# A transformer block on one core: the last batch's feed-forward in halves, row sums in a bank of their own, squares of a pair added by GpSimd, more identity products

## The chip, the cores and the metric

The kernel runs on one NeuronCore of a Trainium2 chip. The metric is the device time of one execution in microseconds. Five engines work beside each other and meet only at semaphores: TensorE (PE; its weight loads are listed as PEld), VectorE (DVE), ScalarE (ACT), GpSimd (POOL) and SyncE (SP), which issues most DMAs. PSUM has eight banks of 128 x 512 fp32 words.

## The reference

Input x has 8 batches of 128 tokens with 256 features. In short:

```
h  = x @ W.T + LoRA(x, adapter of the batch)          # conditioning
z  = h @ W_in.T -> x_t, z_t, b_t, c_t, a              # 32 heads, P = N = 64
state[t] = state[t-1] * exp(-exp(a)) + x_t b_t ; y = state c_t + x_t * D
x1 = x + LayerNorm(y * silu(z_t)) @ W_out.T           # 2048 -> 256, gamma, beta
q, k, v = x1 @ Wq, Wk, Wv ; rms-norm and rotation of q, k
k, v are written to a paged cache; attention reads a window of 128 keys there
a  = softmax(q k / 16) v @ Wo
f  = bitlinear(gelu(bitlinear(a, w1)), w2)            # 256 -> 1024 -> 256
out = x1 + f
```

bitlinear rounds the weights to -1, 0, 1 and each row of its input to 8 bits by the row's largest magnitude.

## The kernel before

Every engine has its own program, written out by hand; the order in each is fixed, and waits on semaphores tie them together. Three stages:

**Mixer** (to about 297 us). The recurrence is computed as masked products over 8 groups of 4 heads and, in each, over 4 pairs of batches. `y_T` holds the gated output, and VectorE adds its squares group by group into `sqs[:, pair, 0:512]` (`squares_added`, L1017): for each pair 256 columns of one 128-row tile and 256 of the other. GpSimd beside it scales W_out and sums its rows (L550, L556).

**Projection** (about 296 to 372 us). TensorE runs, for each batch n, `project(n, 0, 10)`, `square_sum(n)` (L1555: two products of `sqs` with a column of ones, one for each half of 256 columns), the turn of x1 of batch n-1 (`turned`, L1564), `project(n, 10, 16)` (L1545) and the products for q, k, v of n-1 (`qkv`, L1583, three parts; the third waits for the low part of x1, L1211). VectorE starts with the angles of the rotation (L1089 to L1114), the low part of the weights (L1216), then `normed(0)` (L1070 to L1085), which writes x1, and the rotations (L1119, L1125). ScalarE's sine waits for the angles, its deviation (L728) for the sine. GpSimd adds the constant row to x (`shifted`, L565), then gathers cache rows (L569) and multiplies q and k by sine and cosine (L592). Between projection and attention TensorE multiplies an identity (`awake`, L1631): four products of 512 columns, each behind a mean square of the last four batches, and four of 256 behind VectorE's masks (L1313). Then `keys(0)` (L1651) waits for the gathers of batch 0 (L612).

**Attention and feed-forward** (from about 379 us). Eight turns of a pipeline over the batches: scores (L1665), masked maxima on VectorE (L1283), exponentials on ScalarE (L818), turns of the probabilities (L1699) and their copies (L835), products with the values (`weighted`, L1750), output projection (L1707), quantisation (L1298 to L1308), the first feed-forward product (`hidden`, L1718), Gelu (L862), its quantisation, turn (`rounded`, L1732), turning out (L839, L1355), second product (`ffn_output`, L1766), and `finished` (L1370). `weighted` multiplies the probabilities first with the values, then with ones for the row sums, both into bank 7; VectorE's `weights_out` (L1325 to L1333) waits for both, turns and inverts the sums and multiplies. After the eighth turn the last batches drain: attention_out(7), ffn_output(5), ffn_input(7), hidden(7), rounded(6), ffn_output(6), rounded(7), ffn_output(7).

## Time and profile before

| | us |
|---|---|
| median of 3 runs | 476.71 |
| lowest, highest | 475.68, 477.58 |
| the profiled execution's own time | 477.43 |
| its span | 475.6 |
| TensorE busy | 448.4 (94%) |
| VectorE busy | 344.6 (72%) |
| ScalarE busy | 240.1 (50%) |
| GpSimd busy | 133.0 (28%) |

The span goes from the first instruction to the last; the time of the execution has 1.83 us around it. Busy time is time in which at least one instruction of the engine was at work. The profile gives for each stretch also the clock that TensorE was granted, as a share of 2.4 GHz. A timeline row says when a group of instructions started, how long it took in all, and in brackets how long the engine stood before it and what ended that.

### The profile page before, as it was taken

To read this page: it belongs to the slowest core of one execution; us is meant where nothing else is said; L and a number is where in the kernel's file an instruction comes from. 1 tells how busy PE (TensorE), PEld (TensorE's weight loads), DVE (VectorE), ACT (ScalarE), POOL (GpSimd) and SP (SyncE) were. 2 spreads that over 40 slices of the span, in tenths; PEclk is the share of its full clock that TensorE was granted. 3 is DMA by queue.
4 is the path that set the end of the run, shared out by engine and by line. 5 is a ranking of instruction groups with operands and counts; after the bars stand their busy time and mean duration, and the time that the engine had idled before them with its cause. 6 is when DMAs were issued, how large, how long until landed. Compare 5 with 4: busy or idle time off the path is not lost.

```text
span 475.6 us, 9606 instructions
## 1 busy us (share of the span) xinstructions
PE 448.4 (94%) x3498; PEld 365.6 (77%) x3498; DVE 344.6 (72%) x719; ACT 240.1 (50%) x448; POOL 133.0 (28%) x146
## 2 busy tenths in 40 slices
PE   6999999999999999999999999999999898888874
PEld 2579889889889889789789798888898465565552
DVE  1598794986976867958949947855555667899866
ACT  1353454454544634635544625333154368999972
POOL 1775522503403303303304000335421485000000
PEclk9999999999999999999999999999999879999999
DMA  6667324313523522433431100801100101000000
GB/s 224 252 142 220 103 87 88 111 72 82 132 74 75 116 88 60 127 96 70 132 85 61 31 1 1 327 30 56 45 11 24 46 28 54 1 12 25 13 12 33
DMA packets 27050, 38.63 MB, mean 81 GB/s; under 512 B 3013, under 2 KB 22985, under 8 KB 26640
## 3 DMA queue, kind: packets, MB, share of 16 engines
q1 hardware_dynamic: 25616, 35.98, 26.0%
q0 software_dynamic: 1408, 2.33, 1.8%
q8 instruction: 14, 0.23, 0.2%
q14 instruction: 12, 0.10, 0.1%
HBM read 36.96 MB, written 2.23 MB: 82 GB/s over the span
## 4 chain that ended last, share of the span: by engine, by line
PE 82%; ACT 9%; DVE 3%; issue 3%; DMA 1%; SPq 1%; POOL 0%; DVEq 0%; ACTq 0%
PE bank L1545 12%; PE bank L1464 7%; PE bank L1444 7%; PE bank L1512 7%; PE bank L1446 6%; PE bank L1447 6%; PE bank L1479 5%; PE bank L1493 3%; PE bank L1491 3%; PE bank L1492 3%; PE bank L1480 3%; PE bank L1481 3%; PE bank L1503 3%; ACT nwt L818 3%; PE bank L1699 2%
## 5 line engine op out<-in xcount | busy, mean ns | idle before, releaser
L968 DVE TENSOR_TENSOR_SCAN dec<-dec,con 128x1024 f32<-128x1024 f32 x32 | 76.0, 2379 | 0.9 <-DMA dec<-dec_scratch 0.9
L649 ACT COPY bcT<-bank 128x512 f32<-128x512 f32 x64 | 37.5, 586 | 48.8 <-PE bank L1447 48.7
L1545 PE MATMUL bank<-woutT,y_T 128*128 128x257 f32 x256 | 58.0, 380 | 0.0
L686 ACT ACTIVATE sz<-bank 128x512 f32<-128x512 f32 x32 | 19.1, 598 | 73.9 <-PE bank L1481 70.5
L994 DVE TENSOR_TENSOR gT<-bank,dec 128x512 f32<-128x512 f32 x64 | 40.8, 679 | 20.9 <-PE bank L1464 20.6
L1545 PEld LDWEIGHTS bank<-woutT,y_T 128*128 128x128 f32 x256 | 47.9, 190 | 6.4
L1444 PE MATMUL bank<-h0hi,wbc_hi 128*128 128x512 f32 x128 | 52.4, 410 | 0.0
L1446 PE MATMUL bank<-h0lo,wbc_hi 128*128 128x512 f32 x128 | 50.0, 391 | 0.0
L1447 PE MATMUL bank<-h0hi,wbc_lo 128*128 128x512 f32 x128 | 50.0, 390 | 0.0
L1006 DVE TENSOR_TENSOR ysum<-bank,xd 128x512 f32<-128x512 f32 x32 | 22.1, 689 | 32.9 <-PE bank L1512 22.8
L550 POOL TENSOR_SCALAR woutT<-woutT,gam 128x256 f32<-128x256 f32 x16 | 14.8, 924 | 103.7 <-PE bank L1512 103.7
L1479 PE MATMUL bank<-h0hi,wxz_hi 128*128 128x256 f32 x128 | 39.5, 308 | 0.0
L1464 PE MATMUL bank<-bcT 64*128 64x128 f32 x512 | 37.2, 285 | 0.0
L1492 PE MATMUL bank<-wxz_lo,h0hi 128*128 128x256 f32 x128 | 36.2, 283 | 0.0
L1491 PE MATMUL bank<-wxz_hi,h0hi 128*128 128x256 f32 x128 | 36.2, 283 | 0.0
L1493 PE MATMUL bank<-wxz_hi,h0lo 128*128 128x256 f32 x128 | 36.2, 283 | 0.0
L1464 PEld LDWEIGHTS bank<-bcT 64*128 64x128 f32 x512 | 31.1, 187 | 6.6 <-issue 5.6
L1481 PE MATMUL bank<-h0hi,wxz_lo 128*128 128x256 f32 x128 | 36.1, 282 | 0.0
L1480 PE MATMUL bank<-h0lo,wxz_hi 128*128 128x256 f32 x128 | 36.1, 282 | 0.0
L1512 PE MATMUL bank<-gT,x_sb 128*64 128x128 f32 x512 | 35.0, 279 | 0.1
L1512 PEld LDWEIGHTS bank<-gT,x_sb 128*64 128x64 f32 x512 | 27.3, 136 | 5.5 <-issue 5.2
L1444 PEld LDWEIGHTS bank<-h0hi,wbc_hi 128*128 128x128 f32 x128 | 24.0, 187 | 9.5 <-ACT bcT L649 2.7
(254 smaller groups left out, 1004.5 us busy)
## 6 DMA issues: line engine op xcount, KB each, us to landing
dec<-dec_scratch SPq DMA_DIRECT2D x32, 512.0 KB, 5.3
wbc<-in_wbc SPq DMA_DIRECT2D x8, 512.0 KB, 6.3
wxz<-in_wxz SPq DMA_DIRECT2D x8, 512.0 KB, 3.5
woutT<-in_woutT SPq DMA_DIRECT2D x1, 2080.0 KB, 11.8
nwt<-in_w SPq DMA_DIRECT2D x2, 1024.0 KB, 8.8
x<-in_x SPq DMA_DIRECT2D x2, 512.0 KB, 4.8
newkv_scratch<-kvrow SPq DMA_DIRECT2D x8, 128.0 KB, 1.7
out_x<-y_T SPq DMA_DIRECT2D x8, 128.0 KB, 1.7
```

Of the source, the lines that this page charges most:

```text
L968: nc.vector.tensor_tensor_scan(of, of, eye, 0.0, ALU.mult, ALU.add).then_inc(s_scan, 1)
L1444: nc.tensor.matmul(bank[:, u % 2, :], wbc_hi[:, k, ms], h0hi[:, k, sl], start=k == 0, stop=False)
L1446: nc.tensor.matmul(bank[:, u % 2, :], wbc_hi[:, k, ms], h0lo[:, k, sl], start=False, stop=False)
L1447: last = nc.tensor.matmul(bank[:, u % 2, :], wbc_lo[:, k, ms], h0hi[:, k, sl], start=False, stop=k == KD - 1)
L1464: last = nc.tensor.matmul(bank[:, 2 + 2 * s + e, b * PT + i * T:b * PT + (i + 1) * T], bcT[rows, i, ts], bcT[rows, 2 + i, ts], start=True, ...
L1479: nc.tensor.matmul(to, wxz_hi[:, k, zs], h0hi[:, k, pair], start=k == 0, stop=False)
L1480: nc.tensor.matmul(to, wxz_hi[:, k, zs], h0lo[:, k, pair], start=False, stop=False)
L1491: nc.tensor.matmul(to, h0hi[:, k, ts], wxz_hi[:, k, 0:GW], start=k == 0, stop=False)
L1492: nc.tensor.matmul(to, h0hi[:, k, ts], wxz_lo[:, k, 0:GW], start=False, stop=False)
L1493: last = nc.tensor.matmul(to, h0lo[:, k, ts], wxz_hi[:, k, 0:GW], start=False, stop=k == KD - 1)
L1512: last = nc.tensor.matmul(bank[e * HP:(e + 1) * HP, 6, i * PT + b * T:i * PT + (b + 1) * T], x_sb[:, s, b * GW + h * HP:b * GW + (h + 1) * ...
L1545: last = nc.tensor.matmul(bank[:, 4 + n % 2, 0:DM + 1], y_T[:, c, n * T:(n + 1) * T], woutT[:, c, 0:DM + 1], start=c == 0, stop=c == FT - 1)
```

## The change

Four edits.

- Squares: GpSimd adds the two halves of each pair's squares (`squares_merged`): pairs 0 and 1 ahead of `shifted(0)`, pairs 2 and 3 behind it. `square_sum` is then one product, behind the new semaphore `s_sqm`.
- Identity products: one of 512 columns ahead of the four, one of 256 behind the last, and two of 256 into bank 5: after `keys(0)`, and after `keys(1)`.
- Row sums of the last batch go to bank 2, and for it `weighted` does them before the values; VectorE takes up the sums at the new semaphore `s_sum` and waits for the values only before its multiplication.
- The last batch's feed-forward in halves of 512 columns: Gelu, maximum, scaling, turn and turning out; ScalarE turns out the first half (bank 4), VectorE the second (bank 0). `rounded_half(7, ...)` stands between two halves of ffn_output(6). The maximum of hidden(6) is taken before attention_quantised(7), the rest of its quantisation after.

```diff
@@ -301,6 +301,7 @@
         amax = sb("amax", [P, 2, B])
+        ahalf = sb("ahalf", [P, 2])
         qscale = sb("qscale", [P, 2, B])
...
@@ -345,9 +346,9 @@
-        def turned_bank(m):
-
-            return bank[:, 4 if m == B - 1 else 0, :]
+        def sums_bank(n):
+            return bank[:, 2, 0:2 * T] if n == B - 1 else bank[:, 7, 2 * T:4 * T]
...
@@ -570,7 +571,16 @@
+            def squares_merged(p):
+                pool.wait_ge(s_sqs, NG * NP + p + 1)
+                nc.gpsimd.tensor_tensor(sqs[:, p, 0:PT], sqs[:, p, 0:PT], sqs[:, p, PT:2 * PT], ALU.add).then_inc(s_sqm, 1)
+            squares_merged(0)
+            squares_merged(1)
             shifted(0)
+            squares_merged(2)
+            squares_merged(3)
...
@@ -858,14 +868,23 @@
                         act.wait_ge(s_gq, m - 1)
-                    act.wait_ge(s_h, m + 1)
-                    nc.scalar.activation(hid[:, m % 2, :], bank[:, 5:7, :].rearrange("p a n -> p (a n)"),
-                                         ACT.Gelu, scale=back[:, 0, m:m + 1]).then_inc(s_gelu, 1)
+                    if m < B - 1:
+                        act.wait_ge(s_h, m + 1)
+                        nc.scalar.activation(hid[:, m % 2, :], bank[:, 5:7, :].rearrange("p a n -> p (a n)"),
+                                             ACT.Gelu, scale=back[:, 0, m:m + 1]).then_inc(s_gelu, 1)
+                    else:
+                        for c in range(2):
+                            act.wait_ge(s_h, m + 1 + c)
+                            nc.scalar.activation(hid[:, m % 2, c * 512:(c + 1) * 512], bank[:, 5 + c, :],
+                                                 ACT.Gelu, scale=back[:, 0, m:m + 1]).then_inc(s_gelu, 1)
                 if n + 1 < B:
                     exps(n + 1)
             act.wait_ge(s_gt, B - 1)
             act.wait_ge(s_f, B - 3)
             high_halves(B - 2)
+            act.wait_ge(s_gt, B)
+            act.wait_ge(s_f, B - 2)
+            nc.scalar.activation(gqT[:, 1, 0:512], bank[:, 4, 0:256].bitcast(F16), ACT.Identity, bias=magic[:, 2:3]).then_inc(s_gte, 1)
...
@@ -1319,10 +1338,10 @@
-                dve.wait_ge(s_pv, m + 1)
+                dve.wait_ge(s_sum, m + 1)
                 if m:
                     dve.wait_ge(s_o, m)
-                nc.vector.transpose(tsum, bank[:, 7, 2 * T:4 * T]).then_inc(s_dve, 1)
+                nc.vector.transpose(tsum, sums_bank(m)).then_inc(s_dve, 1)
                 dve.wait_ge(s_dve, step.next())
...
@@ -1330,6 +1349,7 @@
                     dve.wait_ge(s_ao, m - 1)
+                dve.wait_ge(s_pv, m + 1)
                 nc.vector.tensor_tensor(oT[:, m % 2, :, :].rearrange("p e n -> p (e n)"), bank[:, 7, 0:2 * T], rsum,
...
@@ -1347,12 +1367,52 @@
+            def scale_made(which, n):
+                dve.wait_ge(s_dve, step.now())
+                nc.vector.tensor_scalar(amax[:, which, n:n + 1], amax[:, which, n:n + 1], Q_EPS, 1.0 / 127.0, ALU.max,
+                                        ALU.mult).then_inc(s_dve, 1)
+                dve.wait_ge(s_dve, step.next())
+                nc.vector.reciprocal(qscale[:, which, n:n + 1], amax[:, which, n:n + 1]).then_inc(s_dve, 1)
+                step.next()
+                nc.vector.tensor_tensor(back[:, which, n:n + 1], amax[:, which, n:n + 1], irms[:, which:which + 1],
+                                        ALU.mult).then_inc(s_dve, 1)
+                dve.wait_ge(s_dve, step.next())
+            def hidden_maximum(m):
+                dve.wait_ge(s_gelu, m + 1)
+                nc.vector.tensor_reduce(amax[:, 1, m:m + 1], hid[:, m % 2, :], AX.X, ALU.max, apply_absolute_value=True).then_inc(s_dve, 1)
+                step.next()
+            def hidden_scaled(m):
+                scale_made(1, m)
+                dve.wait_ge(s_gt, m - 1)
+                nc.vector.tensor_scalar(gq[m % 2], hid[:, m % 2, :], qscale[:, 1, m:m + 1], WORD_MAGIC, ALU.mult, ALU.add).then_inc(s_gq, 1)
+            def hidden_halves(m):
+                for c in range(2):
+                    dve.wait_ge(s_gelu, m + 1 + c)
+                    nc.vector.tensor_reduce(ahalf[:, c:c + 1], hid[:, m % 2, c * 512:(c + 1) * 512], AX.X, ALU.max,
+                                            apply_absolute_value=True).then_inc(s_half, 1)
+                dve.wait_ge(s_half, 2)
+                nc.vector.tensor_tensor(amax[:, 1, m:m + 1], ahalf[:, 0:1], ahalf[:, 1:2], ALU.max).then_inc(s_dve, 1)
+                step.next()
+                scale_made(1, m)
+                dve.wait_ge(s_gt, m - 1)
+                for c in range(2):
+                    sl = slice(c * 512, (c + 1) * 512)
+                    nc.vector.tensor_scalar(gq[m % 2][:, sl], hid[:, m % 2, sl], qscale[:, 1, m:m + 1], WORD_MAGIC,
+                                            ALU.mult, ALU.add).then_inc(s_gq, 1)
             def turned_out(m):
                 dve.wait_ge(s_gt, m + 1)
                 if m >= 2:
                     dve.wait_ge(s_f, m - 1)
-                nc.vector.tensor_scalar(gqT[:, m % 2, :], turned_bank(m).bitcast(F16), HALF_MAGIC, None, ALU.subtract).then_inc(s_gte, 1)
+                nc.vector.tensor_scalar(gqT[:, m % 2, :], bank[:, 0, :].bitcast(F16), HALF_MAGIC, None, ALU.subtract).then_inc(s_gte, 1)
...
@@ -1389,12 +1449,15 @@
                 weights_out(n)
+            hidden_maximum(B - 2)
             attention_quantised(B - 1)
-            hidden_quantised(B - 2)
+            hidden_scaled(B - 2)
             finished(B - 3)
-            hidden_quantised(B - 1)
+            hidden_halves(B - 1)
+            dve.wait_ge(s_gt, B + 1)
+            dve.wait_ge(s_f, B - 2)
+            nc.vector.tensor_scalar(gqT[:, 1, 512:1024], bank[:, 0, 0:256].bitcast(F16), HALF_MAGIC, None, ALU.subtract).then_inc(s_gtl, 1)
             finished(B - 2)
-            turned_out(B - 1)
             finished(B - 1)
...
@@ -1549,11 +1612,9 @@
-                pe.wait_ge(s_sqs, NG * NP + n // 2 + 1)
-                for i in range(2):
-                    at = i * PT + n % 2 * T
-                    last = nc.tensor.matmul(bank[:, n % 2 * 3, 0:1], sqs[:, n // 2, at:at + T], ones[:, 0:1], start=i == 0, stop=i == 1)
-                last.then_inc(s_ss, 1)
+                pe.wait_ge(s_sqm, n // 2 + 1)
+                nc.tensor.matmul(bank[:, n % 2 * 3, 0:1], sqs[:, n // 2, n % 2 * T:(n % 2 + 1) * T], ones[:, 0:1],
+                                 start=True, stop=True).then_inc(s_ss, 1)
...
@@ -1626,16 +1687,18 @@
-            def awake(cols):
-
-                nc.tensor.matmul(bank[:, 0, 0:cols], ident, con[:, 0:cols], start=True, stop=True)
-
+            def awake(cols, at=0):
+                nc.tensor.matmul(bank[:, at, 0:cols], ident, con[:, 0:cols], start=True, stop=True)
+            awake(512)
             for m in range(QL, B):
                 pe.wait_ge(s_qmsq, m - QL + 1)
                 awake(512)
             for n in (1, 3, 5, 7):
                 pe.wait_ge(s_mask, n)
                 awake(256)
+            awake(256)
...
@@ -1671,8 +1734,11 @@
             keys(0)
+            pe.wait_ge(s_qqn, 2)
+            awake(256, 5)
             scores(0)
             keys(1)
+            awake(256, 5)
             pe.wait_ge(s_wo_in, 16)
...
@@ -1717,20 +1783,28 @@
                                                 start=k == 0, stop=k == KD - 1)
-                last.then_inc(s_h, 1)
+                    if c or m == B - 1:
+                        last.then_inc(s_h, 1)
             def rounded(m):
                 pe.wait_ge(s_gq, m + 1)
-                if m < B - 1:
-                    pe.wait_ge(s_kte, min(m + 4, B))
-                    if m:
-                        pe.wait_ge(s_gte, m)
-                else:
-                    pe.wait_ge(s_max, 8 * B)
+                pe.wait_ge(s_kte, min(m + 4, B))
+                if m:
+                    pe.wait_ge(s_gte, m)
                 for c in range(FFT):
-                    last = nc.tensor.transpose(turned_bank(m)[:, c * 64:(c + 1) * 64].bitcast(F16),
+                    last = nc.tensor.transpose(bank[:, 0, :][:, c * 64:(c + 1) * 64].bitcast(F16),
                                                low_half(gq[m % 2], c), ident16[:])
+                last.then_inc(s_gt, 1)
+            def rounded_half(m, half):
+                pe.wait_ge(s_gq, m + 1 + half)
+                pe.wait_ge(s_max, 8 * B)
+                pe.wait_ge(s_gte, m)
+                for c in range(FFT // 2):
+                    last = nc.tensor.transpose(bank[:, 4 - 4 * half, c * 64:(c + 1) * 64].bitcast(F16),
+                                               low_half(gq[m % 2], half * FFT // 2 + c), ident16[:])
                 last.then_inc(s_gt, 1)
...
@@ -1742,18 +1816,21 @@
                     pe.wait_ge(s_fin, min(n - 2, B - 3))
-                for to in range(2):
+                if n == B - 1:
+                    pe.wait_ge(s_max, 8 * B)
+                for to in range(2) if n < B - 1 else (1, 0):
                     for hf, v in enumerate((kv_old, kv_new)):
                         for g in range(AG):
                             rows = slice(g * HD, (g + 1) * HD)
                             of = v[:, n, P + g * HD:P + (g + 1) * HD] if to == 0 else ones[:, 0:HD]
+                            into = sums_bank(n)[rows] if to else bank[rows, 7, 0:2 * T]
                             last = nc.tensor.matmul(
-                                bank[rows, 7, to * 2 * T:(to + 1) * 2 * T].rearrange("p (e t) -> p e t", e=2), of,
+                                into.rearrange("p (e t) -> p e t", e=2), of,
                                 tr[:, n % 2, g * 512:(g + 1) * 512].rearrange("p (e f t) -> p f e t", e=2, f=2)[:, hf],
                                 start=hf == 0, stop=hf == 1)
-                last.then_inc(s_pv, 1)
-
-            def ffn_output(m):
+                    last.then_inc((s_pv, s_sum)[to], 1)
+            def ffn_output(m, c0=0, c1=FFT):
...
@@ -1762,10 +1839,13 @@
                     pe.wait_ge(s_max, 8 * B)
-                for c in range(FFT):
+                for c in range(c0, c1):
+                    if m == B - 1 and c == FFT // 2:
+                        pe.wait_ge(s_gtl, 1)
                     last = nc.tensor.matmul(output_bank(m), gqT[:, m % 2, c * P:(c + 1) * P], w2q[:, c, :],
                                             start=c == 0, stop=c == FFT - 1)
-                last.then_inc(s_f, 1)
+                if c1 == FFT:
+                    last.then_inc(s_f, 1)
...
@@ -1795,8 +1875,10 @@
             rounded(B - 2)
-            ffn_output(B - 2)
-            rounded(B - 1)
+            ffn_output(B - 2, 0, FFT // 2)
+            rounded_half(B - 1, 0)
+            rounded_half(B - 1, 1)
+            ffn_output(B - 2, FFT // 2, FFT)
             ffn_output(B - 1)
 

...
```

## Rows read from the trace of the kernel before

**Rows 1.** Busy time by stretch: length, each engine's busy us, granted clock, DMA share, GB/s.

```profile
312.00:364.00 52.00, 52.00 (x266) 45.80 (x265) 27.70 (x99) 19.72 (x39) 20.95 (x27) 1.00 0.10 29
445.00:455.00 10.00, 7.25 (x76) 5.00 (x75) 9.13 (x35) 9.61 (x18) 0.00 (x0) 1.00 0.04 14
```

**Rows 2.** The same view, single microseconds of the gap after the projection.

```profile
372.00:373.00 1.00, 0.83 (x2) 0.37 (x3) 0.93 (x5) 0.81 (x4) 0.00 (x0) 0.73 0.38 131
375.00:376.00 1.00, 1.00 (x2) 0.33 (x1) 0.81 (x4) 0.98 (x2) 0.69 (x2) 0.56 0.06 11
382.00:383.00 1.00, 0.82 (x3) 0.52 (x4) 0.96 (x8) 0.00 (x0) 0.89 (x1) 0.85 0.00 0
```

**Rows 3.** Timeline of the projection: start, us, engine, line, operation, count, idle before.

```profile
335.23 0.63 PEld L1555 LDWEIGHTS bank<-ones,sqs 128*128 128x128 f32 x4
...
335.69 0.29 PEld L1564 LDWEIGHTS bank<-con,x 128*128 128x128 f32 x2
...
308.62 0.29 PEld L1564 LDWEIGHTS bank<-con,x 128*128 128x128 f32 x2
...
309.81 0.19 DVE L1119 TENSOR_SCALAR nrow<-nrow 128x64 f32<-128x64 f32 x1 [1.90 <-DMA nrow<-in_nrow]
...
311.85 0.42 DVE L1211 TENSOR_TENSOR x1l<-bank,x1h 128x256 fp32r<-128x256 f32 x1
```

**Rows 4.** Timeline of VectorE and GpSimd: in the mixer, then around the angles.

```profile
255.28 1.29 POOL L556 TENSOR_TENSOR wsr<-wsr,woutT 128x256 f32<-128x256 f32 x1
...
255.89 1.23 DVE L1017 TENSOR_TENSOR sqs<-sqs,ysq 128x512 f32<-128x512 f32 x1
...
297.32 1.47 DVE L1017 TENSOR_TENSOR sqs<-sqs,ysq 128x512 f32<-128x512 f32 x2
...
301.53 2.52 DVE L1111 TENSOR_SCALAR rbuf<-rbuf 128x128 f32<-128x128 f32 x2
...
301.57 2.40 POOL L565 TENSOR_TENSOR x<-x,rows 128x1024 f32<-128x1024 f32 x1 [39.45 <-DMA x<-in_x]
...
304.08 0.36 DVE L1114 TENSOR_SCALAR rbuf<-rbuf 128x256 f32<-128x256 f32 x1
...
307.43 0.48 DVE L1085 SCALAR_TENSOR_TENSOR x<-bank,rstd,x 128x256 f32<-128x256 f32 x1
```

**Rows 5.** Timeline of TensorE and GpSimd: the gap, and one stop in the attention.

```profile
372.17 7.12 PE L1631 MATMUL bank<-con 128*128 128x512 f32 x16 [1.81 <-DVE msq L1163]
...
375.55 1.00 POOL L612 DMA_INDIRECT kv_new<-newkv_scratch,wini  x1 [0.30 <-issue]
...
377.40 1.49 PEld L1631 LDWEIGHTS bank<-con 128*128 128x128 f32 x7 [0.24 <-issue]
...
378.91 0.14 PEld L1651 LDWEIGHTS bank<-con,kv_old 128*128 128x128 f32 x1
...
382.18 4.24 PE L1665 MATMUL bank<-kq 32*128 32x256 f32 x16 [0.69 <-DVE mx L1283]
...
453.43 1.03 PE L1766 MATMUL bank<-sqs,y_T 128*128 128x256 bf16 x8 [1.80 <-issue]
```

**Rows 6.** Timeline of the last batch, all engines.

```profile
457.20 1.19 ACT L835 COPY y_T<-bank 128x512 f32<-128x512 f32 x2 [0.32 <-PE bank L1699]
...
459.33 1.05 PE L1750 MATMUL bank<-y_T,ones 128*32 128x256 f32 x16
...
461.45 1.11 ACT L862 ACTIVATE y_T<-bank,back 128x1024 f32<-128x1024 f32 x1 [1.54 <-PE bank L1718]
...
463.30 0.42 DVE L1298 TENSOR_REDUCE amax<-bank 128x1 f32<-128x256 f32 x1 [1.22 <-PE bank L1707]
...
467.87 1.22 DVE L1298 TENSOR_REDUCE amax<-y_T 128x1 f32<-128x1024 f32 x1 [0.44 <-ACT y_T L862]
...
469.57 0.75 DVE L1308 TENSOR_SCALAR y_T<-y_T,qscale 128x1024 f32<-128x1024 f32 x1
...
472.88 0.48 DVE L1370 SCALAR_TENSOR_TENSOR y_T<-bank,back,x 128x256 f32<-128x256 f32 x1 [1.14 <-PE bank L1766]
```

More of the change, by code:

```diff
@@ L197, in build @@
         s_ang, s_sin = sems("ang sin")
-        s_ysq, s_sqs, s_ss, s_var, s_std = sems("ysq sqs ss var std")
+        s_ysq, s_sqs, s_sqm, s_ss, s_var, s_std = sems("ysq sqs sqm ss var std")
         s_wout, s_x1, s_x1t, s_x1e, s_x1l, s_wqh, s_wql = sems("wout x1 x1t x1e x1l wqh wql")
@@ L209, in build @@
         s_kt, s_kte, s_sc, s_max, s_nb, s_exp = sems("kt kte sc max nb exp")
-        s_pt, s_pte, s_pv, s_o = sems("pt pte pv o")
+        s_pt, s_pte, s_sum, s_pv, s_o = sems("pt pte sum pv o")
         s_ao, s_xq, s_xt, s_xte = sems("ao xq xt xte")
-        s_h, s_gelu, s_gq, s_gt, s_gte, s_f, s_fin = sems("h gelu gq gt gte f fin")
+        s_h, s_gelu, s_half, s_gq, s_gt, s_gte, s_gtl, s_f, s_fin = sems("h gelu half gq gt gte gtl f fin")
         s_out = [sem("s_out0"), sem("s_out1")]
@@ L837, in high_halves @@
             def high_halves(m):
-                nc.scalar.activation(gqT[:, m % 2, :], turned_bank(m).bitcast(F16), ACT.Identity, bias=magic[:, 2:3]).then_inc(s_gte, 1)
+                nc.scalar.activation(gqT[:, m % 2, :], bank[:, 0, :].bitcast(F16), ACT.Identity, bias=magic[:, 2:3]).then_inc(s_gte, 1)
             nc.scalar.activation(std[:, 0:1], ones[:, 0:1], ACT.Exp)
```

## The prediction

> **What bounds the kernel now.** I read first the busy time by stage. From 312 to 364 us (LayerNorm's output projection, all eight batches) TensorE is busy for 52.00 of 52.00 us at a granted clock of 1.00 [rows 1]: what shortens its queue there shortens the kernel. Then the same view in single microseconds after the projection: the clock is 0.73 in the microsecond from 372, 0.56 in that from 375, 0.85 in that from 382 [rows 2]. It has two levels, 2.4 and 1.2 GHz, so 0.73 is a fall at 372.46, 0.56 a rise at 375.88, and a second stretch at 1.2 GHz starts at 382.70. Last the timeline, where three places matter: the start of the projection, where TensorE is tied to VectorE; the gap between projection and attention; the last batch's tail, one chain through all engines, in which TensorE is mostly idle.
>
> **Squares: what goes.** Each batch's sum of squares is four passes with a weight load each. From the first of them to the next operation's weight load is 335.69 - 335.23 = 0.46 us, 0.115 us a pass [rows 3]. Two passes go: 0.23 us a batch, 1.84 us in all. But the low part of x1 of batch 0 ends at 311.85 + 0.42 = 312.27, where TensorE is due for its products at its own pace; VectorE can't be earlier there by much, since it waits with the rotations for a transfer that lands at 309.81 [rows 3]. So what batches 0 and 1 save is lost in that wait, and 6 x 0.23 = 1.38 us remain.
>
> **Squares: what comes.** Four adds of 128x256 on GpSimd. Rows 4 show what such an add does beside VectorE: GpSimd's add, started at 255.28 beside a two-input product of VectorE, takes 1.29 us; VectorE's next add, started at 255.89, takes 1.23 us where those at 297.32 take 1.47 / 2 = 0.74. They take turns, and while one has the memory the other's instruction stands. What is left of GpSimd's add once VectorE's product is over is 255.28 + 1.29 - 255.89 = 0.68: alone it takes about 0.7 us. A one-input instruction is held too: the pair at 301.53 took 2.52 us, beside GpSimd's add of x and its row (301.57, 2.40 us) [rows 4].
> The Trainium skill, GPSIMD Engine Reference, section 1 (Specifications), says that GpSimd shares its SBUF interfaces with VectorE and contends with two-input instructions and with one-input ones in a two-port mode. It speaks against this change, and the trace agrees with it: 2.52 us for two instructions of 128x128.
> Now in order. GpSimd may start once the last gated output is written, about 297.4 (VectorE's last two square additions stand from 297.32). Adds 0 and 1 then take turns with VectorE's last square addition and the first angle instruction, and hold VectorE by about 0.45 and 0.65 us: 1.1 us. At 301.57, when x lands and GpSimd's long add asks for the memory, VectorE has not finished as before all but two 128x128 instructions: two more of some 0.4 us are left (the nearest of this shape, at 304.08, takes 0.36). These stand until the long add ends at 303.97, and adds 2 and 3, which follow it at once, take turns with them: 2 x 0.46 (two instructions with their gaps) + 0.2 (a third, 128x128) + 2 x 0.7 = 2.5 us more. The angles' last instruction, at 304.08 before, comes 2.5 us later; behind it stand ScalarE's sine, its table load and the deviation of batch 0, so x1 of batch 0, ended at 307.43 + 0.48 = 307.91, ends near 310.4 [rows 4]. TensorE's turn of x1, at 308.62 before [rows 3], starts at 310.5: 1.9 us later, in a stretch where TensorE bounds. The gathers behind adds 2 and 3 on GpSimd come 1.5 us later and aren't needed before the attention; SyncE passes its wait for the last square addition, ahead of the load of w2, 0.45 us later at most, with earlier loads still in the queue: both free.
> Bounds: nothing, if VectorE's held instructions still end before TensorE asks (there are 0.7 us of room), and 3.6 us, if the stop also makes the clock fall (below). I take 1.9: each hold in the sum has a row. Net: +1.9 - 1.38 = **+0.5 us**. This edit costs more than it saves.
>
> **The gap.** TensorE stops for 1.81 us before the identity products, which then run from 372.17 for 7.12 us [rows 5], 3.4 of them at 1.2 GHz. At 2.4 GHz a pass of 256 columns takes 1.49 / 7 = 0.213 us [rows 5], a product of 256 columns two of them, 0.43, one of 512 columns 0.85. The new first product (512) fills 0.85 of the 1.81 us and leaves a stop of 0.96. If the clock then stays, the queue (one of 512 started when the last mean square is ready, four and then the new one of 256) ends near 378.4 in place of 378.91. The keys it gates can't be earlier: GpSimd issues batch 0's last gather at 375.55, and with some 2.7 us to its landing that is 378.3. Gain 0.5 to 0.6. If the clock falls all the same, the new product at the end costs 0.43 us and gives nothing. The two products of 256 columns in bank 5 stand one while ScalarE copies the keys, one after keys(1), where TensorE waits anyway; at 2.4 GHz they are free.
> The second stretch at 1.2 GHz holds the scores of batch 1, 4.24 us from 382.18 [rows 5]. At 2.4 GHz they, the first turns of the probabilities and ScalarE's four copies (two take 1.19 us [rows 6]) would let the second batch's exponentials start 2.2 us earlier than before, the 0.6 included. Bounds: -2.2 and +0.4. Between 382 and 386 TensorE mostly waits for VectorE's maxima, and the new products stand ahead of it with 0.86 us of work only; the nearest row is that of before, and in it the clock falls. So I take the first fall as avoided and the second not: **-0.6 us**.
>
> **The tail.** Weighted values of the last batch: the ones' products now come first. They take 1.05 us at 459.33, after an equal half [rows 6]; the sums are ready at 459.5 in place of 460.38, and VectorE's turn of them and the output projection move by the same 0.88 us. VectorE's new wait for the values' products (now last, over at 460.4) stands before the multiplication, due at 460.8: free. There this gain is lost: VectorE now has the maximum of hidden(6) ahead of attention's quantisation. It waits for ScalarE's Gelu (461.45 + 1.11 = 462.56) and takes 1.21 us, so that the attention's maximum, at 463.30 before, starts at 463.77: **0.47 us later**. From here in halves: ffn_input at 465.2, hidden(7) at 466.05, first Gelu half at 466.72 (two of four products are 0.43 us less), second half over at 467.9 by the copies' pace; before, the whole Gelu was over just ahead of the maximum at 467.87. The maximum of the second half (1.22 / 2) ends near 468.6 in place of 469.09, the extra maximum of two costs 0.19, the scaling starts at 469.28 in place of 469.57. Then halves overlap: scaling 0.45 (0.75 for the whole), four turns 0.4, ScalarE's half 0.6 beside VectorE's half, and the output products start at 470.9; the other half of batch 6's output (0.5 us) lies between. Before, from the scaling's start to the last instruction were 472.88 - 469.57 = 3.31 us; now 2.75 from 469.28. The last instruction starts at 472.0: **-0.85 us**. Bounds: -1.4 (if Gelu halves cost exactly half) and +0.3 (if each new half pays its fixed part on the chain: about 0.2 us in Gelu, turning out and scaling, and 0.5 of order). The finished rows of batch 6 now come at about 471.3, behind VectorE's half; their transfer still leaves before the last.
> The Trainium skill, ScalarE: Activation LUTs, section "What ACT_TABLE_LOAD costs", gives 280 ns + 0.833 ns an element with a pointer operand, back-to-back ones overlapping by 93 ns; by that two halves would take 1.32 us, an estimate from the page, against 1.11 for the whole in the row, and the tail would gain 0.65.
>
> **Sum.** The profiled execution took 477.43 us for a span of 475.6. 477.43 + 0.5 - 0.6 - 0.85 = 476.5. The median of the runs is 0.72 below it, and the runs lie 1.9 us apart; part of that is likely how long the clock was low in the gap, which the -0.6 already takes. I give half of it: **476.1 us**, 0.1% below the median.
>
> **Rivals.** (a) *The clock falls in the new stop.* TensorE would now stand for 2.2 us among fp32 products, longer than the 1.81 us after which it fell. But a stop of 1.80 us that ends at 453.43 [rows 5] did not make it fall: 1.00 from 445 to 455 [rows 1]. The price is known: 3.4 us at half rate in a stretch bound by TensorE, 1.7 us: 476.1 + 1.7 = 477.8, slower than before. It is decided in the single stop ahead of batch 0's turn of x1, and only if adds 2 and 3 both get their turn there. Chance 0.25.
> (b) *The adds find their room.* If VectorE gets its angle instructions in between, x1 of batch 0 is in time and the saved passes are all that is left: 476.1 - 1.9 = 474.2, with the wait of batches 0 and 1 gone too 473.8. For it: GpSimd has stood idle when x lands at 301.57 [rows 4], so adds 0 and 1 don't delay it; against: the 2.52 us row. Chance 0.27.
> (c) *The clock holds through the whole gap* with the stop at the projection as forecast: another 1.6 us, 474.5. Chance 0.12.
> (d) *The identity products hold nothing* and only lengthen the queue: +0.43 in place of -0.6, 477.1. Chance 0.06.
>
> **Numbers.** The forecast has 0.30, with a range of its own of 475.2 to 477.3. Over 0.5% (2.4 us, about what a measurement of this kernel tells from no change) means below 474.3 or above 479.1. Faster: half of (b), where the gap gives anything more, half of (c), and both together: 0.30. Slower: (a) with the gap's loss: 0.05. The rest, 0.65, is no change. Range for 8 in 10: 473.4 (b with a part of c) to 478.4 (a with a gap that gives nothing).
>
> **What would show it.** In the timeline of VectorE: two or more of VectorE's instructions from 298 to 307 stretched by 0.7 us or more beside GpSimd's adds, and batch 0's turn of x1 on TensorE about 1.9 us after the end of the first ten passes of batch 1. If that stop is under 0.5 us, (b) holds and this step was wrong. Clock under 1.00 between 308 and 316: (a). In the gap, 1.00 from 372 to 379 and under 1.00 after 382 as forecast. In the tail, the attention's maximum 0.5 us later against the last copy of probabilities, and the end 0.85 us nearer to it. The prediction is wrong if the end of the projection, from the last gate, is not 0.5 us later within 0.5.

## The result, and the profile after

| | before | after |
|---|---|---|
| median, us | 477.3 (13 runs, 475.68 to 478.17) | 476.12 (13 runs, 474.17 to 477.99) |
| profiled execution, us | 477.43 | 474.31 |
| its span, us | 475.6 | 472.5 |

The ratio is 0.9973, 95% interval [0.9961, 0.9985]: 1.2 us faster by the medians, 0.27%, less than the 0.5% that counts as a change here. The forecast was 476.1. The profiled execution gained 3.1 us, and the difference between 3.1 and 1.2 is the first thing to explain. Of the changed kernel, first the page's busy times and its row of the granted clock:

```profile
span 472.5 us, 9606 instructions
PE 445.5 (94%) x3490; PEld 362.0 (77%) x3490; DVE 346.5 (73%) x722; ACT 240.9 (51%) x450; POOL 137.2 (29%) x150
PEclk9999999999999999999999999999999999999999
```

In the kernel before that last row had an 8 and a 7 in the slices from 369 to 392 us. The busy time by stretch (columns as in [rows 1]), at the start of the projection, in the two parts of the gap and in the last batch:

```profile
308.00:316.00 8.00, 6.72 (x34) 5.79 (x33) 5.92 (x24) 1.83 (x6) 0.74 (x1) 1.00 0.31 116
372.00:382.00 10.00, 9.17 (x42) 4.59 (x42) 6.63 (x30) 3.61 (x10) 6.71 (x8) 1.00 0.13 41
382.00:392.00 10.00, 8.29 (x85) 5.28 (x86) 7.85 (x39) 9.00 (x21) 8.35 (x11) 1.00 0.12 33
465.00:470.00 5.00, 2.95 (x27) 1.77 (x24) 3.79 (x11) 2.29 (x4) 0.00 (x0) 1.00 0.08 26
```

and the same view of the kernel before:

```profile
372.00:382.00 10.00, 8.86 (x36) 4.73 (x36) 6.04 (x27) 3.61 (x10) 6.80 (x8) 0.83 0.14 41
382.00:392.00 10.00, 9.58 (x64) 6.78 (x68) 6.89 (x39) 7.10 (x16) 7.96 (x9) 0.66 0.11 33
```

A clock of 0.83 over 10 us is 3.4 us at 1.2 GHz, 0.66 is 6.8 us. Both stretches of before [rows 2] are gone from this profile. Where the time went, by markers (each from the one before it, in the two profiles):

| | before | after | difference |
|---|---|---|---|
| last square additions of VectorE start | 297.32 | 297.80 | +0.48 |
| from there to the mean of batch 7 (end of the projection) | 67.00 | 66.65 | -0.35 |
| to the keys of batch 0 | 14.59 | 14.14 | -0.45 |
| to the second batch's exponentials | 12.00 | 9.92 | -2.08 |
| to the end of the last copy of probabilities | 67.48 | 67.49 | +0.01 |
| to the last instruction's start | 14.49 | 13.81 | -0.68 |
| to the end | 2.72 | 2.69 | -0.03 |

The sum is -3.1. Two thirds of it lie in one line, the second stretch at 1.2 GHz. The mixer's +0.48 is not the change's: that marker lies between 297.05 and 298.73 in all profiles of this study.

**The start of the projection.** Timeline of the changed kernel, VectorE, GpSimd and TensorE:

```profile
297.80 1.82 DVE L1036 TENSOR_TENSOR sqs<-sqs,ysq 128x512 f32<-128x512 f32 x2
...
298.02 2.19 POOL L577 TENSOR_TENSOR sqs<-sqs 128x256 f32<-128x256 f32 x2 [35.41 <-DVE y_T L1028]
...
299.55 0.81 DVE L1108 TENSOR_TENSOR rbuf<-pos,con 128x128 f32<-128x128 f32 x1
300.39 0.36 DVE L1112 TENSOR_SCALAR rbuf<-rbuf 128x128 f32<-128x128 f32 x2
...
301.98 0.42 DVE L1125 SCALAR_TENSOR_TENSOR rbuf<-rbuf 128x256 f32<-128x256 f32 x1
301.99 2.63 POOL L566 TENSOR_TENSOR x<-x,rows 128x1024 f32<-128x1024 f32 x1 [1.78 <-DMA x<-in_x]
302.44 2.47 DVE L1127 SCALAR_TENSOR_TENSOR rbuf<-rbuf 128x256 f32<-128x256 f32 x1
...
304.58 1.59 POOL L577 TENSOR_TENSOR sqs<-sqs 128x256 f32<-128x256 f32 x2
304.94 1.31 DVE L1130 TENSOR_SCALAR rbuf<-rbuf 128x128 f32<-128x128 f32 x2
306.29 0.36 DVE L1133 TENSOR_SCALAR rbuf<-rbuf 128x256 f32<-128x256 f32 x1
...
309.64 0.48 DVE L1104 SCALAR_TENSOR_TENSOR x<-bank,rstd,x 128x256 f32<-128x256 f32 x1
310.18 0.44 PE L1625 MATMUL bank<-con,x 128*128 128x128 f32 x2 [1.28 <-DVE x L1104]
```

The two engines take turns as forecast: VectorE's pair takes 1.82 against 1.47 us [rows 4], its first angle instruction 0.81, and L1127, which starts 0.45 us after GpSimd's long add, 2.47 (0.42 in a profile without these adds). TensorE, which before passed here without a stop [rows 3], stands for 1.28 us and waits for VectorE's x1.

**The last batch.** The same timeline, from attention's output on:

```profile
459.06 1.11 ACT L873 ACTIVATE y_T<-bank,back 128x1024 f32<-128x1024 f32 x1 [1.54 <-PE bank L1784]
...
460.20 1.22 DVE L1385 TENSOR_REDUCE amax<-y_T 128x1 f32<-128x1024 f32 x1 [1.39 <-ACT y_T L873]
461.34 0.41 DVE L1317 TENSOR_REDUCE amax<-bank 128x1 f32<-128x256 f32 x1
...
462.77 0.29 PE L1749 MATMUL bank<-ident,y_T 128*128 128x128 f16 x2 [1.90 <-DVE y_T L1327]
...
464.33 1.26 ACT L878 ACTIVATE y_T<-bank,back 128x512 f32<-128x512 f32 x2 [0.76 <-PE bank L1784]
...
466.66 0.61 PE L1845 MATMUL bank<-sqs,y_T 128*128 128x256 bf16 x4 [1.54 <-ACT y_T L849]
467.00 0.88 DVE L1407 TENSOR_SCALAR y_T<-y_T,qscale 128x512 f32<-128x512 f32 x2
...
468.18 1.59 PE L1845 MATMUL bank<-sqs,y_T 128*128 128x256 bf16 x12
...
469.81 0.48 DVE L1430 SCALAR_TENSOR_TENSOR y_T<-bank,back,x 128x256 f32<-128x256 f32 x1 [0.51 <-PE bank L1845]
```

The maximum of hidden(6) (L1385, 1.22 us) stands directly ahead of attention's (L1317), which starts 5.34 us after the last copy of probabilities ended, against 4.91 before [rows 6]. From it to the last instruction it is 8.47 us against 9.58.

**How to count low stretches without a profile.** Every run lists the mean granted clock of its execution. 3.4 us at 1.2 GHz cost 0.5 x 3.4 / 475 = 0.0036 of it, so 0.996, 0.993, 0.989 and 0.986 are one to four such pieces. By this count the kernel before had 1.9 a run (75 runs beside the experiments), the changed one 1.6 in the 13 runs here and 1.8 in all 25. Within each of the changed kernel and its variants a piece is worth 0.77 us (a line fitted through 118 runs); the 75 runs of the kernel before give only 0.35, so the price differs from kernel to kernel. A run without any low stretch (0.999 or 1.0) is one of several outcomes of the changed kernel, 3 of its 25 runs, and the profile caught one; of the 75 runs of the kernel before none is like that. So what the profile gained beyond the medians' 1.2 us is for the most part luck.

### The profile page after: what moved, and what is told of

Its sections match the earlier page's. It is cut to its first block, busy times and chain, and to the rows that moved or that the text cites. A ratio compares the mean times of both kernels' runs of the same rounds, so it can differ in the third digit from the quotient of the medians.

```text
span 472.5 us, 9606 instructions
## 1 busy us (share of the span) xinstructions
PE 445.5 (94%) x3490; PEld 362.0 (77%) x3490; DVE 346.5 (73%) x722; ACT 240.9 (51%) x450; POOL 137.2 (29%) x150
## 4 chain that ended last, share of the span: by engine, by line
PE 79%; ACT 11%; DVE 5%; issue 3%; DMA 1%; POOL 0%; SPq 0%; DVEq 0%; ACTq 0%
PE bank L1608 9%; PE bank L1527 7%; PE bank L1507 7%; PE bank L1575 7%; PE bank L1509 6%; PE bank L1510 6%; PE bank L1542 5%; ACT nwt L828 3%; PE bank L1556 3%; PE bank L1555 3%; PE bank L1554 3%; PE bank L1543 3%; PE bank L1544 3%; PE bank L1566 3%; PE bank L1765 2%
```

## Experiments

Each table gives the median, the ratio to the kernel before with its interval, the pieces of 3.4 us at 1.2 GHz in a run, and four markers of the profile: the end of the projection from the last square additions (before 67.00), the second batch's exponentials from there (26.59), and, from the last copy of probabilities, attention's maximum (4.91) and the last instruction (14.49).

**Each part alone.** Kernel before plus the squares' edits (`sq_only`), plus the identity products (`awake_only`), plus both edits of the last batch (`tail_only`), each as in the diff of the change.

> The kernel before with the squares' edit alone. My theory: GpSimd's adds and VectorE's two-input and angle instructions take turns, x1 of batch 0 comes 1.7 us later and TensorE stands for 1.3 us ahead of its turn (none before); six batches save 0.23 us each behind it: the stretch from VectorE's last square additions to mu of batch 7 is 0.3 to 0.4 us shorter, and the median 0.3 us below the kernel before. Rival (the adds find room, the passes are all that changes): no stop, 1.4 to 1.8 us shorter. Second rival (the stop brings the clock down): a clock under 1.00 between 308 and 316 us and 1.4 us slower.

> The kernel before with the four more identity products alone. My theory: where the clock stays at 2.4 GHz in the gap the first keys come 0.45 us earlier and the second batch's exponentials 2.5 us earlier after mu of batch 7; but it stays only in some executions, so the median gains 0.2 to 0.6 us, and the executions fall into groups 1.7 us apart by stretches of 3.4 us at 1.2 GHz. Rival (the products do what they are put there for in most executions): the median gains 2 us or more. Second rival (they hold nothing): the median loses 0.4 us and the share of slow executions is that of before.

> The kernel before with the last batch's row sums in bank 2 and its feed-forward in halves alone. My theory: from the last copy of the probabilities to the last instruction 13.8 us in place of 14.5, 0.7 us off the median, whatever the clock does; the maximum of attention's output 0.4 us later than before from that copy. Rival (part of the gain in the tail depends on the other edits): less than 0.4 us.

| | median | ratio | pieces | proj. | exps | max. | last |
|---|---|---|---|---|---|---|---|
| sq_only | 476.87 | 0.9988 [0.9979, 0.9997] | 1.7 | 66.62 | 25.15 | 4.90 | 14.48 |
| awake_only | 477.23 | 0.9989 [0.9975, 1.0003] | 1.2 | 67.06 | 26.22 | 4.91 | 14.49 |
| tail_only | 477.27 | 1.0003 [0.9991, 1.0016] | 3.1 | 66.98 | 26.46 | 5.33 | 14.43 |

The runs of before beside them: 477.47, with 1.9 pieces. The squares gain 0.38 us at the projection (0.35 in the first profile of the changed kernel, 0.42 in the second below), and 0.6 in the median. The identity products gain 0.24 in the median, within the interval, but their clock differs clearly: 4 of the 12 runs of `awake_only` have no low stretch (0.999 or 1.0, on average 475.6 us, the other eight 477.6), against none of the 29 runs of before beside them. Over all kernels here such runs are 15 of 59 with the four products and none of 134 without them or with only two. The last batch's edits gain nothing in the mean, though a profile at full clock has the last instruction 0.68 us nearer. The three medians' gains add up to 1.04, about the 1.2 of the whole. What `tail_only` loses shows in its own timeline of TensorE:

```profile
464.94 0.29 PE L1737 MATMUL bank<-ident,y_T 128*128 128x128 f16 x2 [1.90 <-DVE y_T L1318]
465.79 1.89 PE L1772 MATMUL bank<-w1q,y_T 128*128 128x512 bf16 x4 [0.57 <-ACT y_T L854]
467.47 1.06 PE L1784 MATMUL bank<-ident,y_T 128*128 128x128 f16 x8
...
469.74 0.61 PE L1833 MATMUL bank<-sqs,y_T 128*128 128x256 bf16 x4 [1.21 <-ACT y_T L840]
```

The four products of the first feed-forward take 1.89 us, in a profile at full clock 1.04; 3.42 us from 465 on are at 1.2 GHz. Price on the chain: 14.43 - 13.81 = 0.6 us. And the clock falls more often: 3.1 pieces a run against 1.9.

**No add that VectorE must wait for** (`adds_three`). GpSimd adds only pairs 1 to 3, behind x1 of batch 0; batches 0 and 1 keep their two products.

```diff
-            squares_merged(0)
-            squares_merged(1)
             shifted(0)
-            squares_merged(2)
-            squares_merged(3)
...
+                if n == 0:
+                    pool.wait_ge(s_x1, 1)
+                    for p in range(1, NP):
+                        squares_merged(p)
...
-                pe.wait_ge(s_sqm, n // 2 + 1)
+                if n < 2:
...
+                pe.wait_ge(s_sqm, n // 2)
```

> The changed kernel, but pair 0 keeps its two products a batch, and GpSimd adds pairs 1 to 3 only once x1 of batch 0 is written. My theory: no add stands beside the angles, so TensorE has no stop ahead of its turn of x1 of batch 0, and the stretch to mu of batch 7 is 1.0 to 1.1 us shorter than in the changed kernel, 1.4 shorter than in the one before; median 1.0 us below the changed kernel. Rival (the stop came from something else, as the landing of x or the norm row): the stop of 1.3 us stays and the time is that of the changed kernel.

Measured: 475.52, ratio 0.9957 [0.9944, 0.9969], 1.7 pieces; projection 65.69, 0.96 us less than in the changed kernel. VectorE, GpSimd and TensorE in its timeline:

```profile
302.81 2.52 DVE L1130 TENSOR_SCALAR rbuf<-rbuf 128x128 f32<-128x128 f32 x2
...
305.37 0.36 DVE L1133 TENSOR_SCALAR rbuf<-rbuf 128x256 f32<-128x256 f32 x1
...
308.72 0.48 DVE L1104 SCALAR_TENSOR_TENSOR x<-bank,rstd,x 128x256 f32<-128x256 f32 x1
309.29 2.08 POOL L577 TENSOR_TENSOR sqs<-sqs 128x256 f32<-128x256 f32 x3 [1.47 <-DVE x L1104]
...
310.01 0.42 PE L1632 MATMUL bank<-con,x 128*128 128x128 f32 x2
```

The long add still stretches L1130 to 2.52 us, as before, but x1 of batch 0 ends 10.59 us after the last square additions (after: 12.32, before: 10.59) and TensorE doesn't stop. Three adds of 128x256 take 2.08 us, 0.69 each: the estimate of 0.7 for a lone add holds. This settles the squares: the saved passes of six batches are worth 1.31 us, and the adds beside VectorE's chain cost 0.96.

**Where the tail's gain goes** (`sums_only`: kernel before plus the row sums alone; `tail_max_after`: `tail_only` with the maximum behind attention's quantisation, as below; `no_bank5`: the changed kernel without the two identity products into bank 5).

```diff
-            hidden_maximum(B - 2)
             attention_quantised(B - 1)
+            hidden_maximum(B - 2)
```

> The kernel before with the last batch's row sums first and in bank 2, nothing else. My theory: VectorE's turn of the sums, the output projection and the attention's maximum all come 0.88 us earlier after the last copy of the probabilities (maximum at 4.0 us), and all of it reaches the end: last instruction 13.6 to 13.8 us after the copy, median 0.7 to 0.9 us below the kernel before. Rival (Gelu of batch 6, unmoved at 461.45, holds the end): last instruction within 0.3 us of 14.5.

> The kernel before with the tail's edit alone (row sums in bank 2, halves), but the maximum of hidden(6) behind the attention's quantisation of batch 7, as before. My theory: the maximum of hidden(6) ahead of it makes VectorE late and leaves TensorE standing 1.9 us where it stood 0.6 before, and the clock then falls in the tail in most executions and gives back the 0.7 us. So here the attention's maximum comes 4.0 us after the last copy (5.3 with the swap, 4.9 before), the last instruction 13.0 to 13.2 us after it, the low stretches are about as many as before (some 2 of 3.4 us an execution, 3 with the swap), and the median is 1.2 to 1.5 us below the kernel before. Rival (the halves themselves bring the clock down or cost what they save): the last instruction at 13.8 us or later, median within 0.5 us of before.

> The changed kernel without the two identity products into bank 5; the two in bank 0 stay. My theory: the products of bank 0 hold the clock through the first low stretch (372 to 376 before), those of bank 5 help in the second (from 382), so here the clock is 1.00 from 372 to 379, under 1.00 after 380 in more executions than in the changed kernel, mean number of low stretches up by 0.5 or more, median 0.5 us above the changed kernel. Rival (bank 5's products do nothing): same median and same groups as the changed kernel within 0.3 us.

| | median | ratio | pieces | proj. | exps | max. | last |
|---|---|---|---|---|---|---|---|
| sums_only | 476.58 | 0.9986 [0.9975, 0.9998] | 2.2 | 67.06 | 26.23 | 4.04 | 13.62 |
| tail_max_after | 476.76 | 0.9984 [0.9966, 1.0002] | 2.6 | 67.01 | 25.06 | 4.03 | 12.84 |
| no_bank5 | 476.69 | 0.9992 [0.9978, 1.0006] | 2.4 | 66.64 | 25.18 | 5.34 | 13.80 |

The markers are clear. The sums alone bring attention's maximum 0.87 us nearer and the end with it (14.49 to 13.62); the halves bring another 0.78 (to 12.84); the maximum's place in the changed kernel takes 0.97 of that back (13.81). The medians follow only in part, and with more pieces at 1.2 GHz than in the runs of before beside them (1.8) in all of them: undoing the swap lowers the count from 3.1 to 2.6, no further. That the swap alone brings the clock down was my theory, and it holds at most in part. For the two products in bank 5 the medians differ by 0.57 us and the pieces by 0.8 in their favour (0.6 against all 25 runs of the changed kernel), with intervals that overlap: likely a small help, not shown.

**Both corrections** (`best`: `adds_three` with the swap undone), **the same again, and with the stops of the tail filled.**

> The changed kernel with both mends: pair 0 keeps two products and GpSimd adds pairs 1 to 3 once x1 of batch 0 is written; the maximum of hidden(6) behind the attention's quantisation. My theory: projection 1.3 us shorter than before, tail 1.3 to 1.5 shorter, gap as in the changed kernel: median 2.5 to 3.5 us below the kernel before, 474 to 475. Rival (the clock falls in the tail all the same): 475.5 or above.

`best` took 473.09, ratio 0.992 [0.9899, 0.9941], 0.6 pieces. Since that could be luck with the clock, the changed kernel and `best` ran once more (`after_again`, `best_again`), beside a version of `best` with three identity products in the tail, `best_tail_products`:

```diff
             ffn_output(B - 3)
+            awake(256, 3)
             ffn_input(B - 1)
+            awake(256, 3)
             hidden(B - 1)
             rounded(B - 2)
+            awake(512, 3)
             ffn_output(B - 2, 0, FFT // 2)
```

> The changed kernel once more, as the yardstick for the two beside it. Its profiles and runs so far had 476.12 us with a mean of 1.6 stretches of 3.4 us at 1.2 GHz in an execution. Expected by every theory: 476.1 us within 0.5, ratio to the kernel before 0.997 to 0.998. What the profile adds: if the two stretches at 1.2 GHz come and go by chance, this execution has another set of them than the first (none from 372 to 475), and the differences at the markers follow the prices measured so far: 1.1 us for the first 3.4 us at 1.2 GHz between 382 and 392, 0.6 us for 3.4 us in the last batch.

> The adds of pairs 1 to 3 on GpSimd only after x1 of batch 0, and the maximum of hidden(6) behind attention's quantisation, as in the version that took 473.09 us. If that time was the version's own, it comes again: 473.1 within 0.6 us, 2.5 to 3.5 below the changed kernel beside it. If it was luck with the clock (0.6 stretches of 3.4 us at 1.2 GHz in an execution, against 1.6 to 3.1 in the others), this run shows 1.5 to 2.5 stretches and 474 to 475 us: the sum of the two structural gains alone, 0.96 us in the start of the projection and 0.97 in the last batch, is 1.9 us below the changed kernel, 474.2.

> The version before it with three identity products more in the last batch: 256 columns ahead of ffn_input(7), 256 ahead of hidden(7), 512 behind rounded(6), all into bank 3, where TensorE otherwise stands for 1.2 to 1.5 us. Theory: these stops bring the clock down in the last batch, which costs 0.6 us for 3.4 us at 1.2 GHz and 1.4 for 6.8. With the stops filled the clock stays at 1.00 from 460 to the end, the last instruction starts 12.8 us after the last copy of the probabilities (14.20 in the profile of the version without them, where the clock was low from 464 to 469), and the time is 0.3 to 1.0 us below the version beside it. Rival 1: the fall is set by what TensorE did before 460, so the clock falls in the last batch all the same: 14.2 or more, no gain. Rival 2: the products are not free, as TensorE still is at one when the chain wants it (0.2 to 0.4 us each): last instruction at 13.1 to 13.6 with the clock at 1.00, and the time is the same or up to 0.7 us longer.

| | median | ratio | pieces | proj. | exps | max. | last |
|---|---|---|---|---|---|---|---|
| after_again | 475.98 | 0.9976 [0.9959, 0.9993] | 2.0 | 66.58 | 25.61 | 5.34 | 15.27 |
| best_again | 473.65 | 0.9921 [0.9906, 0.9935] | 1.2 | 65.72 | 24.06 | 4.04 | 14.40 |
| best_tail_products | 472.94 | 0.991 [0.9896, 0.9924] | 0.3 | 65.73 | 24.09 | 4.05 | 12.85 |

`after_again` is the same program as the changed kernel, and its profile shows what the clock alone does. Busy time by stretch:

```profile
382.00:392.00 10.00, 9.40 (x80) 6.13 (x84) 6.62 (x35) 8.27 (x19) 8.49 (x10) 0.83 0.14 36
465.00:470.00 5.00, 3.79 (x26) 2.70 (x25) 3.20 (x11) 2.88 (x4) 0.00 (x0) 0.57 0.08 26
```

Its exponentials come 1.55 us later than in the first profile and its last instruction 1.46 us later, with the projection (66.58) and attention's maximum (5.34) where they were. So two profiles of before and after can lie 3.1 us apart, or 0.4 (spans of 475.6 and 475.2); only the markers that have no low stretch between them, and the medians, say what the change did.

The same view of `best_again` and then of `best_tail_products`:

```profile
460.00:465.00 5.00, 2.46 (x17) 1.02 (x14) 4.76 (x14) 2.60 (x4) 0.00 (x0) 0.85 0.08 26
465.00:470.00 5.00, 4.45 (x24) 3.05 (x24) 2.37 (x8) 0.94 (x2) 0.00 (x0) 0.50 0.08 26
```

```profile
460.00:465.00 5.00, 3.95 (x22) 1.69 (x22) 4.76 (x14) 2.85 (x4) 0.00 (x0) 1.00 0.08 26
465.00:470.00 5.00, 2.23 (x20) 1.46 (x20) 1.82 (x5) 0.69 (x1) 0.00 (x0) 1.00 0.16 52
```

With the stops filled the clock stays at 1.00, and the last instruction starts at 12.85, as in the full-clock profile of `tail_max_after` (12.84): the products delay nothing. This is TensorE's timeline of it:

```profile
459.22 0.60 PE L1699 MATMUL bank<-con 128*128 128x256 f32 x2
...
460.12 0.65 PE L1699 MATMUL bank<-con 128*128 128x256 f32 x2
460.84 1.04 PE L1791 MATMUL bank<-w1q,y_T 128*128 128x512 bf16 x4
462.35 0.62 PE L1803 MATMUL bank<-ident,y_T 128*128 128x128 f16 x8 [0.47 <-DVE y_T L1392]
462.81 1.08 PE L1699 MATMUL bank<-con 128*128 128x512 f32 x2
```

The median is 0.7 us below `best_again` and the pieces fall from 1.2 to 0.3. But `best`, the same program, has 473.09 and 0.6 pieces; against the twelve runs of both (473.1, 0.9 pieces) the median gains 0.2 us. The ratios' intervals overlap, so a gain in time is not shown. The gain at the markers (14.19 and 14.40 to 12.85) and in the clock is in the profile, and four of the five runs have a mean clock of 0.999 or more, against four of twelve. `best` itself was confirmed: 473.09, and 473.65 in `best_again`, 2.3 us below `after_again` on the same chip. `best_tail_products` has the lowest median here, 4.3 us (0.9%) below the kernel before and 3.0 below the changed one.

## Why the prediction was right in its time, and where its steps failed

The time came out, 476.1 against 476.12, and the sum of its steps did not come out step by step.

- **Squares, +0.5: failed.** Measured -0.35 in the profile of after and -0.38 in `sq_only` (-0.6 in its median); the text said that beyond 0.5 us from +0.5 this step is wrong. The saved 1.38 was right (1.31 in `adds_three`). The mechanism of the cost was right too: the instructions that it named are stretched, and TensorE stands at x1 of batch 0. The mis-sized term is that stop's +1.9: it measured +1.08 (TensorE's turn of x1, 12.38 us after the last square additions against 11.30). At the last square additions and the first angle instruction VectorE is held for 0.35 + 0.53 = 0.88 us (1.82 against 1.47, and 0.81 against 0.28 in `adds_three`; forecast 1.1). From the long add on, the forecast had two instructions of 0.46 us still to come, one of 0.2 and two full turns of 0.7. The rows show less of both: L1125 takes its usual 0.42 us beside the start of the long add, and only L1127 waits, until 0.29 us after that add's end; the pair of L1130 takes 1.31 us beside adds 2 and 3, where a pair of that size alone takes 0.36 (L1112), so it is held by about 0.95 us (an estimate from these two rows) in place of 1.4. The angles' last instruction came 8.49 us after the last square additions in place of 6.76, +1.73 where 2.5 was said, and 0.65 of it went into the room that TensorE's turn had.
- **Rival (a)**, the clock falls in that stop: no. 1.00 from 308 to 316 beside a stop of 1.28 us. **Rival (b)**, the adds find their room: no in the changed kernel, where the stop is above the 0.5 us named; `adds_three` makes room for them, and TensorE's turn is in time.
- **The gap, -0.6 with the first fall avoided and the second not: near in size, wrong in both halves of its account.** Keys of batch 0 came 0.45 us earlier, as said. But that was no work of the new products: `sq_only`, `tail_only`, `sums_only` and `tail_max_after`, which lack them, have their keys at 14.05 to 14.15 too. The fall at 372, read from one profile, is in none of the twelve others. The second stretch was 6.8 us long, 3.4 long or absent, and the exponentials stood at 26.2 to 26.6, 25.1 to 25.6 and 24.05 accordingly. It is there that the products count, which the forecast did not expect: the stretch is absent in five of the seven profiles with all four of them and in none of the six others. The profile of after looks like rival (c), and so do some of the runs, not all: the products alone bring the pieces from 1.9 to 1.2 and gain 0.24 us in the median and 0.5 in the mean, between the forecast's -0.6 and rival (d)'s +0.43 and far from (c).
- **The tail, -0.85: right in its mechanism at full clock, wrong in the mean.** Attention's maximum came 0.43 us later (forecast 0.47) behind the maximum of hidden(6), and the end 0.68 nearer. From that maximum to the last instruction the forecast had 8.23 us and the profile has 8.47: 0.04 more ahead of Gelu, 0.12 in the halves of Gelu (1.26 us for both, forecast 1.18) and of its maximum, the rest behind the scaling. The Trainium skill, ScalarE: Activation LUTs, section "What ACT_TABLE_LOAD costs", gave 1.32 for the two halves by an estimate; the trace's 1.26 is a little nearer to that than to my 1.18. The 0.65 that I put beside it doesn't follow: the sum already had 1.18 for the halves, so the page's 1.32 takes 0.14 from 0.85 and leaves 0.71, an estimate, and the 0.68 measured has other terms in it too. What the forecast left out is the clock in the last batch: in the profile of before it stayed up there; now TensorE stands 1.90, 0.57 and 1.54 us among short products, and the runs of `tail_only` gain 0.2 us in the median and nothing in the mean, with 3.1 pieces against 1.9.
- **The offset, -0.36** (the profiled execution was taken to be slower than the median): the longer series of before has 477.3, so it was 0.13.

So from 477.43 the forecast went +0.5 - 0.6 - 0.85 - 0.36 = -1.31; by the medians of the single parts it was -0.6 - 0.24 - 0.2 - 0.13 = -1.17. The squares came out 1.1 us better than forecast, and gap, tail and offset together 1.24 us worse (0.36, 0.65, 0.23). So it was luck that the time was met: the errors cancel. What stays open is what decides from one execution to the next whether the clock falls in the second part of the gap: the four products make it rarer, but it did and did not fall in profiles of the same program.

## What to carry to other kernels

An add given to GpSimd is not free beside VectorE: put it where VectorE's chain is not the one that TensorE waits for next, even if its result then comes too late for the first users. In a stage that is one chain through all engines, put a reduction that nobody awaits soon behind the chain's own instruction, and fill TensorE's stops with products whose result nobody reads. Before a difference of profiles is explained, compare the clock of both, stretch by stretch; a change of one microsecond is read from markers that have the same clock between them and from the medians.

## What the runs showed of the hardware that was not expected

- One program in two profiles, two sets of low stretches: none, or 3.42 us from 383 and 6.84 from 465.
- Identity products in the stops of the gap don't hold the clock in every execution, but only with all four of them are there runs without a low stretch (15 of 59, against 0 of 134).
- 3.4 us at 1.2 GHz cost 1.0 to 1.55 us at the start of the attention (exponentials at 25.06 to 25.61 in place of 24.05) and 0.6 to 1.4 in the tail (`tail_only` 0.6, `best` 14.20 against 12.84); 6.8 us in the tail cost 1.4 to 1.6 (`adds_three`, `after_again`, `best_again`). In the mean over runs it was 0.77 a piece in the changed kernels and 0.35 in the kernel before.
- In the tail, where TensorE is busy for about half the time, the clock still counted: `best_again` took 2.77 us for the last twelve products and `best_tail_products` 1.60.
- VectorE's instruction beside GpSimd's add of 128x1024 lasts until about that add's end (2.47 us in place of 0.42), unless it starts with the add (L1125, 0.42 us); beside adds of 128x256 VectorE is held for a shorter time (0.81 in place of 0.28, and a pair 1.31 where a pair of that size alone takes 0.36).
- Gelu in two halves takes 0.15 us more than in one piece (1.26 against 1.11), so halves pay only where the next engine can start on the first.
